# Attention and experts on eight cores: masks in 32-row pieces, reciprocals in PSUM, two low parts moved to VectorE, new orders

## The chip, the cores and the metric

The kernel runs on the eight cores of one Trainium2 chip. Each core computes 512 of the 4096 tokens on its own; the cores exchange nothing. The metric is the device time of the slowest core in microseconds (us). Each core has a TensorE (matrix products, results in PSUM), a VectorE, a ScalarE, a GpSimd, and DMA queues, here all issued from SyncE. Each engine takes its instructions in order, and engines wait for each other on semaphores.

## What is computed

The reference is one transformer layer on x of 4 x 1024 x 256, with residuals:

```python
x = x + attn(layernorm(x))      # 16 query heads, 2 key heads, head width 16, a window of 64 keys around each query
x = x + moe(layernorm(x))       # 16 experts of 256x256, the best 6 by softmax, gates made to sum to 1
```

In the attention the scores are q k over the window, softmax over its 64 places, and the sum over v; places outside the sequence count with a key and a value of zero. The result is multiplied by Wo. In the experts each token's output is the sum of x @ W_e times its gate.

## The kernel before

A core has 512 tokens and 32 more at either side (HALO), in four tiles of 128. A unit of attention is a tile and one of the two key heads, so there are eight units, 0 to 7; unit k belongs to tile k // 2. A unit of experts, M(k), is a tile and a pair of experts, 32 in all: six matmuls of 512 columns, since each operand is split in a high and a low part (we_h and we_l, x2_h and x2_l) and three of the four products are kept, each over two chunks of the contraction.

Every engine's program is a loop over a list of tags written out by hand: PE_ORDER, ACT_ORDER, DVE_ORDER (VectorE), POOL_ORDER (GpSimd) and SP_ORDER (the DMA issues). A tag is a kind of step and a number. The kinds that matter here, in the order of the data:

- LA, LV (VectorE), LP (GpSimd, the reciprocal root), LX (VectorE): the first layernorm. T on TensorE and TC on ScalarE (chunk 0: half on VectorE) transpose the result; WQ (ScalarE) and WK (VectorE) lay out weights; w_in lands in two parts, w0 and w1.
- K and Q (TensorE; K and Q copies on VectorE and ScalarE) are the projections, F are matmuls on dummy data that keep TensorE busy.
- S(k): the scores of unit k, 32 matmuls into the PSUM tensor a_ps. S and SM on VectorE take the maximum of each query, MT (TensorE) transposes it, QM (VectorE, L661) puts it into the queries.
- SF(k), L890, writes the mask into a_ps: the selecting matrix ident_b times far, which holds 0 inside the window and -1e30 outside. ST(k), L898, adds the transposed scores. ScalarE's ST (L502) is the exponential; PH (L508) its high part in f16; PL (L438) the low part, prob - prob_h, all eight on GpSimd.
- VT, V2: the values in three parts. PV(k): probabilities times values, into a bank of misc. On VectorE, PV adds three parts (L674) and takes the reciprocal of the denominator into the SBUF tile rden (L676); PD (L683) multiplies.
- OT, WO: transposition and the output product; BO on GpSimd adds the bias to x; WS, WA, XN, X2T: the second layernorm and its transposition; LG, R (ten small steps a tile on VectorE, with RE on ScalarE): the gates. RW splits the router's weight.
- E(e): an expert's weight, high part on ScalarE (L497), low part on VectorE (L642) or GpSimd (L431). M(k) is read out by ScalarE and summed by GpSimd (M, MY), or by VectorE (M); MA joins both. Y writes a tile out.

There is one a_ps, so SF(k) and S(k) wait for the exponential or the maximum of the one ahead of them (wait_a). misc has two banks used in turn by VT, MT, PV, OT, WO, X2T, LG in the order of TensorE; a step waits until the one two places ahead has been read (wait_misc). For PV this is the semaphore o_rec, behind the reciprocal. M uses the two banks of e_ps with K, Q and T, and, after ST(7), six banks in turn. GpSimd builds the masks in step UP, between LP(1) and LP(2): ident_b, four selections on 64-row halves of far, four on 32-row parts of upper_f, which VectorE's S needs as upper.

Of the kernel before, what the change touches and what calls it, by code (L numbers as in the profile page):

```python
# [6 lines left out]
P = 128  # L7
# [3 lines left out]
GROUPS = 2  # L11
HD = DIM // HEADS
# [83 lines left out]
]  # L96
ACT_ORDER = [
# [7 lines left out]
]  # L105
DVE_ORDER = [
# [61 lines left out]
def build(nc, x_in, xr_in, w0_in, w1_in, wo_in, rows_in, ew, out):  # L168
    with ExitStack() as ctx:
# [24 lines left out]
        hot = sb("hot", [P, P], F32R)  # L194
        ident = sb("ident", [P, P], F32)
        ident_b = sb("ident_b", [P, P], BF16)
        far = sb("far", [P, P], BF16)
        upper = sb("upper", [P, PER_GROUP, QB], U8)
        upper_f = sb("upper_f", [P, PER_GROUP, QB], BF16)
        expo = sb("expo", [P, 8], F32)  # L200
# [89 lines left out]
        def heads_out(k, w):  # L290

            return misc_bank(("PV", k))[:, 0:PER_TILE * PAIRS * w].rearrange("p (a w) -> p a w", w=w)
# [723 lines left out]
```

## Time and profile before

The median of three runs is 102.22 us (101.97 to 102.22). The profiled execution took 102.05 us.

| of the profiled execution, slowest core | |
|---|---|
| its own time, and the span from first to last instruction | 102.05 us, 100.0 us |
| spans of the eight cores | 98.6 to 100.0 us |
| TensorE busy | 91.1 us (91%), 903 matmuls |
| VectorE busy | 68.6 us (69%), 213 instructions |
| GpSimd busy | 61.0 us (61%), 70 instructions |
| ScalarE busy | 49.4 us (49%), 104 instructions |
| chain that ended last, by engine | TensorE 60%, VectorE 14%, issue 7%, ScalarE 7%, GpSimd 6%, DMA 2% |
| granted TensorE clock | 0.999 of full speed |

The busy time of an engine is the time in which it had an instruction under way. Matmuls overlap, so the duration of one is longer than its distance from the next; the prediction goes by distances of starts. The chain is followed back from the last instruction, at each step to what released it. Seven of the ten slices of 10 us have TensorE busy at over 9.2 us.

### The profile page before, as it was taken

To read this page: it belongs to the slowest core of one execution; us is meant where nothing else is said; L and a number is where in the kernel's file an instruction comes from. 1 tells how busy PE (TensorE), PEld (TensorE's weight loads), DVE (VectorE), ACT (ScalarE), POOL (GpSimd) and SP (SyncE) were. 2 spreads that over 40 slices of the span, in tenths; PEclk is the share of its full clock that TensorE was granted. 3 is DMA by queue.
4 is the path that set the end of the run, shared out by engine and by line. 5 is a ranking of instruction groups with operands and counts; after the bars stand their busy time and mean duration, and the time that the engine had idled before them with its cause. 6 is when DMAs were issued, how large, how long until landed. Compare 5 with 4: busy or idle time off the path is not lost.

```text
span 100.0 us, 2536 instructions; the slowest of 8 cores (98.6 to 100.0 us)
## 1 busy us (share of the span) xinstructions
PE 91.1 (91%) x903; PEld 71.0 (71%) x903; DVE 68.6 (69%) x213; ACT 49.4 (49%) x104; POOL 61.0 (61%) x70
## 2 busy tenths in 40 slices
PE   5979887999979979999999999999989999999950
PEld 4748674777747747786788888888758888888840
DVE  5377597408982997988599992915478975855681
ACT  5003577899379969403987565110233470064200
POOL 6557470089959946990405799998554578005920
PEclk9999999999999999999999999999999999999999
DMA  2999997337427000000000000000000000000031
GB/s 61 142 262 243 315 308 285 67 148 216 118 95 216 0 3 7 0 7 0 0 0 10 0 0 0 0 0 0 0 0 0 7 0 0 0 27 26 0 105 52
DMA packets 3035, 6.80 MB, mean 68 GB/s; under 512 B 336, under 2 KB 1616, under 8 KB 3024
## 3 DMA queue, kind: packets, MB, share of 16 engines
q1 hardware_dynamic: 3024, 6.65, 23.2%
q8 instruction: 7, 0.11, 0.4%
q14 instruction: 4, 0.03, 0.1%
HBM read 6.12 MB, written 0.52 MB: 66 GB/s over the span
## 4 chain that ended last, share of the span: by engine, by line
PE 60%; DVE 14%; issue 7%; ACT 7%; POOL 6%; DMA 2%; DVEq 0%; POOLq 0%
PE a_ps L953 27%; PE e_ps L953 16%; PE a_ps L898 3%; PE misc L927 3%; POOL rstd L424 3%; DMA xh<-x_in 2%; ACT we_h L497 2%; ACT prob_h L508 2%; ACT prob L502 2%; POOL upper_f L418 2%; DVE o L683 2%; PE a_ps L876 2%; PE misc L921 2%; DVE qm L661 2%; DVE acc L735 1%
## 5 line engine op out<-in xcount | busy, mean ns | idle before, releaser
L438 POOL TENSOR_TENSOR prob_l<-prob,prob_h 128x1024 f16<-128x1024 f32 x8 | 17.4, 2184 | 5.9 <-ACT prob_h L508 5.8
L953 PE MATMUL a_ps<-we_h,x_h 128*128 128x512 f32 x40 | 16.4, 410 | 0.0
L953 PE MATMUL a_ps<-we_h,x_l 128*128 128x512 f32 x40 | 15.8, 395 | 0.0
L953 PE MATMUL a_ps<-we_l,x_h 128*128 128x512 f32 x40 | 15.7, 394 | 0.0
L449 POOL TENSOR_TENSOR acc_p<-acc_p,tmp 128x512 f32<-128x512 f32 x8 | 10.4, 1296 | 4.3 <-ACT tmp L536 3.9
L431 POOL TENSOR_TENSOR we_l<-we_raw,we_h 128x512 fp32r<-128x512 f32 x8 | 10.7, 1340 | 3.7 <-ACT we_h L497 3.7
L735 DVE SCALAR_TENSOR_TENSOR acc<-a_ps,gate,acc 128x256 f32<-128x256 f32 x18 | 8.7, 482 | 2.7 <-PE a_ps L953 2.3
L502 ACT ACTIVATE prob<-a_ps 128x1024 f32<-128x1024 f32 x8 | 8.2, 1023 | 4.5 <-PE a_ps L898 4.4
L449 POOL TENSOR_TENSOR acc_p<-tmp 128x512 f32<-128x512 f32 x4 | 5.2, 1299 | 8.5 <-ACT tmp L536 8.4
L536 ACT ACTIVATE tmp<-e_ps,gate 128x256 f32<-128x256 f32 x15 | 6.3, 471 | 7.3 <-POOL acc_p L449 6.7
L497 ACT ACTIVATE we_h<-we_raw 128x512 fp32r<-128x512 f32 x16 | 9.2, 634 | 0.0
L953 PE MATMUL e_ps<-we_h,x_h 128*128 128x512 f32 x22 | 9.2, 418 | 0.0
L953 PEld LDWEIGHTS a_ps<-we_h,x_l 128*128 128x128 f32 x40 | 7.5, 188 | 1.7
L953 PE MATMUL e_ps<-we_h,x_l 128*128 128x512 f32 x22 | 8.7, 395 | 0.0
L953 PE MATMUL e_ps<-we_l,x_h 128*128 128x512 f32 x22 | 8.7, 394 | 0.0
L953 PEld LDWEIGHTS a_ps<-we_l,x_h 128*128 128x128 f32 x40 | 7.5, 189 | 1.5
L953 PEld LDWEIGHTS a_ps<-we_h,x_h 128*128 128x128 f32 x40 | 7.5, 188 | 1.5
L508 ACT ACTIVATE prob_h<-prob 128x1024 f16<-128x1024 f32 x8 | 8.5, 1057 | 0.1
L859 PE MATMUL e_ps<-xT,wq 128*128 128x128 f32 (+1 forms) x48 | 8.3, 316 | 0.0
L647 DVE COPY_PREDICATED a_ps<-upper,a_ps 128x256 f32<-128x256 uint8 x8 | 3.4, 424 | 5.6 <-PE a_ps L876 5.5
L859 PEld LDWEIGHTS e_ps<-xT,wq 128*128 128x128 f32 x48 | 6.7, 191 | 0.7
L642 DVE TENSOR_TENSOR we_l<-we_raw,we_h 128x512 fp32r<-128x512 f32 x8 | 6.9, 878 | 0.0
(138 smaller groups left out, 199.5 us busy)
## 6 DMA issues: line engine op xcount, KB each, us to landing
we_raw<-ew SPq DMA_DIRECT2D x8, 512.0 KB, 5.3
x<-xr_in SPq DMA_DIRECT2D x1, 512.0 KB, 11.3
out<-y SPq DMA_DIRECT2D x4, 128.0 KB, 1.8
xh<-x_in SPq DMA_DIRECT2D x3, 128.0 KB, 3.5
xh<-x_in SPq DMA_DIRECT2D x1, 256.0 KB, 5.3
wo<-wo_in SPq DMA_DIRECT2D x1, 256.0 KB, 10.6
w<-w_in SPq DMA_DIRECT2D x1, 195.5 KB, 4.6
w<-w_in SPq DMA_DIRECT2D x1, 144.0 KB, 4.7
```

The lines of the kernel that those rows point to most:

```text
L431: nc.gpsimd.tensor_tensor(we_l[:, k], we_raw[:, k], we_h[:, k].bitcast(F32), ALU.subtract).then_inc(e_low_pool, 1)
L438: nc.gpsimd.tensor_tensor(prob_l2[:, k % 2], prob2[:, k % 2], prob_h2[:, k % 2], ALU.subtract).then_inc(pl_pool, 1)
L449: nc.gpsimd.tensor_tensor(acc_p[:, :], tmp[:, 0, :] if a == 1 else acc_p[:, :], tmp[:, a % 2, :], ALU.add).then_inc(p_seq, 1)
L497: nc.scalar.activation(we_h[:, k], we_raw[:, k], ACT.Copy).then_inc(e_high, 1)
L502: nc.scalar.activation(prob2[:, k % 2].rearrange("p (s b n) -> p b s n", s=PER_TILE, b=RG), a_ps[:, :, 0:PER_TILE * P].rearrange("p b (s n ...
L508: nc.scalar.activation(prob_h2[:, k % 2], prob2[:, k % 2], ACT.Copy).then_inc(ph_done, 1)
L536: last = nc.scalar.activation(dst, unit_bank(k, h), ACT.Copy, scale=scale)
L642: nc.vector.tensor_tensor(we_l[:, k], we_raw[:, k], we_h[:, k].bitcast(F32), ALU.subtract).then_inc(e_low_dve, 1)
L647: nc.vector.copy_predicated(both[:, :, :, 0:QB], upper[:, :, :].rearrange("p (b s) n -> p b s n", b=RG), both[:, :, :, WINDOW:KEYS]).then_ ...
L735: nc.vector.scalar_tensor_tensor(out=dst, in0=unit_bank(k, h), scalar=scale, in1=before, op0=ALU.mult, op1=ALU.add).then_inc(acc_seq, 1)
L859: last = nc.tensor.matmul(eb[:, i * n:(i + 1) * n], wq[:, g, kc, j * P:(j + 1) * P], xT[:, kc, HALF + toks.start:HALF + toks.stop], start= ...
L953: last = nc.tensor.matmul(eb, x[:, c, toks], w[:, 2 * g:2 * g + 2, c, :], start=(n == 0), stop=(n == len(parts) - 1))
```

## The change

The diff does four things.

1. The mask: far becomes [128, 2, 128], one 128-column matrix for each half h of the queries of a 64-token piece, in each of four 32-row groups. SF makes eight matmuls of 32 rows and 128 columns where it made four of 64 rows and 256 columns. GpSimd's selections on far become eight of 32x256 (two for each row group) and a step of their own, UP(1), behind LP(3) with a semaphore far_up; UP(0) keeps ident_b and upper_f. SF waits for far_up.
2. The reciprocals are written into the PSUM bank of the PV that they belong to, behind its results, and PD reads them there. Since the bank is then read by PD, the step two places on waits for PD (o_done) in place of the reciprocal. rden goes; a tile spare, not used, takes its place.
3. PL(6) and PL(7) leave POOL_ORDER and stand in DVE_ORDER, behind R(18); the code for PL on VectorE was there.
4. The four orders are new; SP_ORDER is not touched. On TensorE, S(2) and S(3) now stand ahead of SF(1), S(4) ahead of SF(3); VT(2) and VT(3) stand together; M(3), M(0), M(1) are the first expert units, and LG(1) is behind M(1). On ScalarE WQ(1) is first and TC(0) third. The low parts E stay where they were, the even ones with VectorE and the odd ones with GpSimd, in other places of the lists. The lists below are cut after the part that the prediction speaks of.

```diff
 POOL_ORDER = [
-    ("LP", 0), ("LP", 1), ("UP", 0), ("LP", 2), ("LP", 3), ("E", 3), ("V2", 0), ("PL", 0), ("PL", 1), ("E", 1), ("BO", 1), ("BO", 2), ("BO", 0),
-    ("V2", 1), ("PL", 2), ("PL", 3), ("E", 11), ("WA", 0), ("PL", 4), ("V2", 2), ("PL", 5), ("E", 5), ("WA", 1), ("E", 13), ("WA", 2), ("E", 9), ("M",
...
+    ("LP", 0), ("LP", 1), ("UP", 0), ("LP", 2), ("LP", 3), ("UP", 1), ("V2", 0), ("E", 7), ("PL", 0), ("E", 1), ("PL", 1), ("BO", 0), ("E", 3), ("V2",
+    1), ("PL", 2), ("BO", 1), ("PL", 3), ("V2", 2), ("WA", 0), ("PL", 4), ("PL", 5), ("WA", 1), ("E", 9), ("BO", 2), ("E", 5), ("BO", 3), ("E", 11),
+    ("WA", 2), ("E", 13), ("M", 1), ("M", 2), ("M", 4), ("MY", 0), ("M", 9), ("V2", 3), ("M", 10), ("M", 12), ("MY", 1), ("E", 15), ("WA", 3), ("M",
+    17), ("M", 18), ("M", 20), ("MY", 2), ("M", 25), ("M", 26), ("M", 28), ("MY", 3),
 ]
 ACT_ORDER = [
-    ("TC", 0), ("WQ", 0), ("WQ", 1), ("Q", 0), ("Q", 1), ("TC", 1), ("E", 3), ("E", 1), ("E", 2), ("RW", 0), ("VT", 0), ("Q", 2), ("E", 5), ("TC", 2),
...
+    ("WQ", 1), ("WQ", 0), ("TC", 0), ("Q", 0), ("Q", 1), ("TC", 1), ("E", 0), ("TC", 2), ("E", 2), ("VT", 0), ("Q", 2), ("E", 4), ("ST", 0), ("V2",
+    0), ("E", 7), ("Q", 3), ("PH", 0), ("E", 6), ("Q", 4), ("VT", 1), ("E", 1), ("Q", 5), ("RW", 0), ("ST", 1), ("PH", 1), ("ST", 2), ("VT", 2), ("E",
+    3), ("Q", 6), ("V2", 1), ("PH", 2), ("V2", 2), ("Q", 7), ("VT", 3), ("ST", 3), ("V2", 3), ("OT", 0), ("PH", 3), ("E", 12), ("E", 9), ("ST", 4),
+    ("PH", 4), ("ST", 5), ("X2T", 0), ("E", 5), ("OT", 1), ("PH", 5), ("E", 8), ("E", 14), ("E", 15), ("E", 11), ("E", 10), ("E", 13), ("ST", 6),
+    ("OT", 2), ("RE", 0), ("ST", 7), ("X2T", 1), ("PH", 7), ("PH", 6), ("M", 0), ("M", 1), ("RE", 1), ("M", 2), ("M", 4), ("M", 8), ("X2T", 2), ("M",
+    9), ("M", 10), ("M", 12), ("RE", 2), ("OT", 3), ("M", 16), ("M", 17), ("X2T", 3), ("M", 18), ("RE", 3), ("M", 20), ("M", 24), ("M", 25), ("M",
+    26), ("M", 28),
 ]
 DVE_ORDER = [
-    ("LA", 0), ("LV", 0), ("LA", 1), ("LV", 1), ("LX", 0), ("LX", 1), ("WK", 0), ("EX", 0), ("TC", 0), ("LA", 2), ("LA", 4), ("K", 0), ("LV", 2),
-    ("UP", 0), ("LX", 2), ("LA", 3), ("S", 0), ("LV", 3), ("SM", 0), ("LX", 3), ("LX", 4), ("S", 1), ("K", 1), ("SM", 1), ("VT", 0), ("QM", 0), ("QM",
-    1), ("E", 2), ("S", 2), ("SM", 2), ("PV", 0), ("S", 3), ("SM", 3), ("QM", 2), ("K", 2), ("VT", 1), ("PD", 0), ("E", 0), ("QM", 3), ("RW", 0),
-    ("PV", 1), ("VT", 2), ("PD", 1), ("S", 4), ("SM", 4), ("WO", 0), ("PV", 2), ("S", 5), ("SM", 5), ("QM", 4), ("WS", 0), ("PD", 2), ("WA", 0),
-    ("PV", 3), ("PD", 3), ("XN", 0), ("QM", 5), ("E", 4), ("E", 10), ("X2T", 0), ("WO", 1), ("WS", 1), ("S", 6), ("SM", 6), ("LG", 0), ("WA", 1),
...
+    ("LA", 0), ("LV", 0), ("LA", 1), ("LV", 1), ("LX", 0), ("EX", 0), ("LX", 1), ("LA", 2), ("TC", 0), ("LV", 2), ("WK", 0), ("LA", 4), ("LA", 3),
+    ("LV", 3), ("LX", 2), ("K", 0), ("UP", 0), ("LX", 4), ("LX", 3), ("S", 0), ("SM", 0), ("S", 1), ("SM", 1), ("QM", 0), ("VT", 0), ("K", 1), ("E",
+    0), ("E", 4), ("S", 2), ("SM", 2), ("QM", 1), ("S", 3), ("SM", 3), ("QM", 2), ("VT", 1), ("E", 2), ("QM", 3), ("K", 2), ("PV", 0), ("PD", 0),
+    ("VT", 2), ("S", 4), ("SM", 4), ("PV", 1), ("PD", 1), ("VT", 3), ("QM", 4), ("S", 5), ("SM", 5), ("WO", 0), ("RW", 0), ("WS", 0), ("PV", 2),
+    ("PD", 2), ("WA", 0), ("QM", 5), ("PV", 3), ("PD", 3), ("XN", 0), ("E", 6), ("X2T", 0), ("S", 6), ("SM", 6), ("LG", 0), ("WO", 1), ("S", 7),
+    ("SM", 7), ("QM", 6), ("R", 0), ("PV", 4), ("WS", 1), ("PD", 4), ("WA", 1), ("R", 1), ("PV", 5), ("R", 2), ("PD", 5), ("R", 3), ("QM", 7), ("XN",
+    1), ("E", 8), ("R", 4), ("E", 12), ("WO", 2), ("WS", 2), ("X2T", 1), ("LG", 1), ("R", 5), ("R", 6), ("R", 10), ("WA", 2), ("R", 11), ("R", 7),
+    ("R", 8), ("R", 12), ("R", 9), ("E", 10), ("XN", 2), ("R", 13), ("M", 3), ("R", 14), ("R", 15), ("R", 16), ("R", 17), ("R", 18), ("PL", 7), ("PL",
+    6), ("R", 19), ("M", 11), ("M", 6), ("X2T", 2), ("M", 5), ("LG", 2), ("M", 13), ("PV", 6), ("PD", 6), ("R", 20), ("R", 21), ("PV", 7), ("PD", 7),
...
 ]
 PE_ORDER = [
-    ("T", 0), ("F", 14), ("F", 15), ("F", 16), ("K", 0), ("Q", 0), ("Q", 1), ("S", 0), ("T", 1), ("VT", 0), ("K", 1), ("S", 1), ("Q", 2), ("MT", 0),
-    ("T", 2), ("SF", 0), ("ST", 0), ("MT", 1), ("Q", 3), ("SF", 1), ("ST", 1), ("Q", 6), ("Q", 5), ("S", 2), ("Q", 4), ("PV", 0), ("S", 3), ("VT", 1),
-    ("MT", 2), ("K", 2), ("SF", 2), ("ST", 2), ("MT", 3), ("PV", 1), ("VT", 2), ("SF", 3), ("ST", 3), ("OT", 0), ("Q", 7), ("S", 4), ("WO", 0), ("PV",
-    2), ("S", 5), ("F", 17), ("MT", 4), ("F", 18), ("PV", 3), ("SF", 4), ("ST", 4), ("MT", 5), ("OT", 1), ("SF", 5), ("X2T", 0), ("ST", 5), ("WO", 1),
-    ("LG", 0), ("S", 6), ("M", 1), ("PV", 4), ("S", 7), ("MT", 6), ("M", 5), ("VT", 3), ("SF", 6), ("PV", 5), ("ST", 6), ("MT", 7), ("X2T", 1), ("OT",
-    2), ("SF", 7), ("ST", 7), ("LG", 1), ("WO", 2), ("M", 0), ("M", 2), ("M", 6), ("M", 8), ("M", 9), ("M", 4), ("M", 13), ("M", 3), ("M", 11), ("M",
...
+    ("T", 0), ("F", 14), ("F", 15), ("F", 16), ("Q", 0), ("K", 0), ("Q", 1), ("S", 0), ("T", 1), ("T", 2), ("K", 1), ("S", 1), ("VT", 0), ("MT", 0),
+    ("Q", 2), ("SF", 0), ("ST", 0), ("MT", 1), ("Q", 3), ("S", 2), ("VT", 1), ("Q", 4), ("S", 3), ("MT", 2), ("Q", 5), ("SF", 1), ("ST", 1), ("MT",
+    3), ("K", 2), ("PV", 0), ("SF", 2), ("ST", 2), ("Q", 6), ("VT", 2), ("VT", 3), ("S", 4), ("Q", 7), ("PV", 1), ("SF", 3), ("ST", 3), ("OT", 0),
+    ("MT", 4), ("S", 5), ("WO", 0), ("PV", 2), ("SF", 4), ("ST", 4), ("F", 17), ("MT", 5), ("PV", 3), ("SF", 5), ("ST", 5), ("F", 18), ("X2T", 0),
+    ("OT", 1), ("S", 6), ("LG", 0), ("WO", 1), ("S", 7), ("MT", 6), ("PV", 4), ("M", 3), ("SF", 6), ("PV", 5), ("ST", 6), ("MT", 7), ("M", 0), ("SF",
+    7), ("OT", 2), ("ST", 7), ("X2T", 1), ("WO", 2), ("M", 1), ("LG", 1), ("M", 2), ("M", 4), ("M", 11), ("M", 8), ("M", 10), ("M", 9), ("M", 6),
...
 ]
...
-        far = sb("far", [P, P], BF16)
+        far = sb("far", [P, SUB // QB, P], BF16)
...
-        rden = sb("rden", [P, 2, PER_TILE * PAIRS], F32)
...
-        ones_up, ident_up, masks_up, upper_up = sem("ones_up"), sem("ident_up"), sem("masks_up"), sem("upper_up")
+        ones_up, ident_up, masks_up, far_up, upper_up = sem("ones_up"), sem("ident_up"), sem("masks_up"), sem("far_up"), sem("upper_up")
...
+        def inverses(k):
+            return misc_bank(("PV", k))[:, PER_TILE * PAIRS * VW:PER_TILE * PAIRS * (VW + 1)]
...
-            nc.gpsimd.memset(far[:, :], 0.0).then_inc(ones_up, 1)
+            nc.gpsimd.memset(far[:, :, :], 0.0).then_inc(ones_up, 1)
...
-                if kind == "UP":
+                if kind == "UP" and k == 0:
...
-                    for r in range(2):
-                        part = far[r * SUB:(r + 1) * SUB, :]
+                    for r in range(RG):
...
-                        nc.gpsimd.affine_select(out=part, in_=part, compare_op=ALU.is_ge, fill=FAR, base=0,
-                                                pattern=[[1, P]], channel_multiplier=-1).then_inc(masks_up, 1)
-                    for r in range(2):
-                        part = far[r * SUB:(r + 1) * SUB, :]
-                        pool.wait_ge(masks_up, 3 + r)
-                        nc.gpsimd.affine_select(out=part, in_=part, compare_op=ALU.is_ge, fill=FAR, base=WINDOW - 1,
-                                                pattern=[[-1, P]], channel_multiplier=1).then_inc(masks_up, 1)
-                    for r in range(RG):
-                        pool.wait_ge(masks_up, 5 + r)
...
-                    pool.wait_ge(masks_up, 5 + RG)
+                    pool.wait_ge(masks_up, 1 + RG)
+                if kind == "UP" and k == 1:
+                    for r in range(RG):
+                        if r > 0:
+                            pool.wait_ge(far_up, r)
+                        part = far[grp(r), :, :]
+                        nc.gpsimd.affine_select(out=part, in_=part, compare_op=ALU.is_ge, fill=FAR, base=0,
+                                                pattern=[[-QB, SUB // QB], [1, P]], channel_multiplier=-1).then_inc(far_up, 1)
+                    for r in range(RG):
+                        part = far[grp(r), :, :]
+                        pool.wait_ge(far_up, RG + r)
+                        nc.gpsimd.affine_select(out=part, in_=part, compare_op=ALU.is_ge, fill=FAR, base=WINDOW - 1,
+                                                pattern=[[QB, SUB // QB], [-1, P]], channel_multiplier=1).then_inc(far_up, 1)
+                    pool.wait_ge(far_up, 2 * RG)
...
                 if kind == "UP":
-                    dve.wait_ge(masks_up, 5 + RG)
+                    dve.wait_ge(masks_up, 1 + RG)
...
-                        nc.vector.reciprocal(rden[:, k % 2, :], heads_out(k, HD + 1)[:, :, HD]).then_inc(o_rec, 1)
+                        nc.vector.reciprocal(inverses(k), heads_out(k, HD + 1)[:, :, HD]).then_inc(o_rec, 1)
...
-                        nc.vector.reciprocal(rden[:, k % 2, :], part[:, :, 3 * HD]).then_inc(o_rec, 1)
+                        nc.vector.reciprocal(inverses(k), part[:, :, 3 * HD]).then_inc(o_rec, 1)
...
-                                            rden[:, k % 2, :].rearrange("p (s a b) -> p s a b", s=PER_TILE, b=1).broadcast_to([P, PER_TILE, PAIRS, HD]),
+                                            inverses(k).rearrange("p (s a b) -> p s a b", s=PER_TILE, b=1).broadcast_to([P, PER_TILE, PAIRS, HD]),
...
                 if kind == "MT":
...
                 if kind == "PV":
-                    if last[1] // GROUPS in WHOLE:
-                        pe.wait_ge(o_done, nth(DVE_ORDER, ("PD", last[1])))
-                    else:
-                        pe.wait_ge(o_rec, nth(DVE_ORDER, last))
+                    pe.wait_ge(o_done, nth(DVE_ORDER, ("PD", last[1])))
...
                 if kind == "SF":
...
-                    pe.wait_ge(masks_up, 5)
-                    for b in range(RG):
-                        half = slice(b % 2 * SUB, (b % 2 + 1) * SUB)
-                        one = ident_b[half, half].rearrange("p (s n) -> p s n", s=1).broadcast_to([SUB, PER_TILE * SETS, SUB])
-                        nc.tensor.matmul(a_ps[:, b, 0:PER_TILE * P], far[half, :], one, start=True, stop=False)
+                    pe.wait_ge(far_up, 2 * RG)
+                    for h in range(SUB // QB):
+                        for b in range(RG):
+                            cols = a_ps[:, b, 0:PER_TILE * P].rearrange("p (a n) -> p a n", n=SUB)[:, :, h * QB:(h + 1) * QB]
+                            one = ident_b[grp(b), grp(b)].rearrange("p (a n) -> p a n", a=1).broadcast_to([QB, PER_TILE * SETS, QB])
+                            nc.tensor.matmul(cols, far[grp(b), h, :], one, start=(h == 0), stop=False)
...
```

## Rows read from the trace of the kernel before

**Rows 1.** TensorE's list of waits; columns: us in total, times, us of the longest.

```profile
PE misc L921 <- DVE o L683: 1.1, 2, 0.7
...
PE e_ps L841 <- DVE kst L632: 0.5, 1, 0.5
PE e_ps L841 <- DVE xn L611: 0.4, 1, 0.4
```

**Rows 2.** Timeline, GpSimd, start; columns: start us, us, engine line operation, [idle before <-releaser].

```profile
6.88 0.73 POOL L408 TENSOR_SCALAR_AFFINE_SELECT far<-far 64x128 bf16<-64x128 bf16 x2
...
8.54 1.96 POOL L418 TENSOR_SCALAR_AFFINE_SELECT upper_f<-upper_f 32x256 bf16<-32x256 bf16 x4
```

**Rows 3.** Timeline, TensorE, up to M(2); starts less starts give the distances.

```profile
8.03 1.10 PE L848 MATMUL e_ps<-xT,wk 128*128 128x256 f32 x4
...
16.95 0.73 PE L898 MATMUL a_ps<-qm,kst 32*128 32x128 f32 x16
...
19.19 0.73 PE L898 MATMUL a_ps<-qm,kst 32*128 32x128 f32 x16
19.85 1.99 PE L859 MATMUL e_ps<-xT,wq 128*128 128x256 f32 x8
...
23.26 0.19 PE L915 MATMUL misc<-v,prob_h 128*128 128x49 bf16 x1
...
23.75 0.59 PE L876 MATMUL a_ps<-kst,q 32*64 32x96 f32 x32
24.27 0.44 PE L866 MATMUL misc<-ident,kst 128*128 128x128 f32 x2
...
25.09 0.92 PE L848 MATMUL e_ps<-xT,wk 128*128 128x192 f32 x4
...
28.78 0.39 PE L890 MATMUL a_ps<-ident_b,far 64*128 64x256 bf16 x4
29.10 0.73 PE L898 MATMUL a_ps<-qm,kst 32*128 32x128 f32 x16
...
31.02 0.59 PE L876 MATMUL a_ps<-kst,q 32*64 32x96 f32 x32
...
51.87 0.40 PE L953 MATMUL a_ps<-we_h,x_h 128*128 128x512 f32 x1
```

**Rows 4.** Timeline, ScalarE: WQ, and exp and PH of unit 0.

```profile
7.74 0.73 ACT L464 ACTIVATE wq<-w 128x256 f32<-128x256 f32 x2
...
17.74 1.03 ACT L502 ACTIVATE prob<-a_ps 128x1024 f32<-128x1024 f32 x1 [0.48 <-PE a_ps L898]
18.80 1.06 ACT L508 ACTIVATE prob_h<-prob 128x1024 f16<-128x1024 f32 x1
```

**Rows 5.** View of tile w: the second issue, and times to landing.

```profile
L364 SPq DMA_DIRECT2D w<-w_in x1: 429/429/429, 2.6 to 2.6; - x1
...
DMA to landing us min/median/max: 4.6/4.7/4.7
```

**Rows 6.** Timeline, VectorE: E, RW, PV(2), XN(2), PD(7).

```profile
18.42 0.68 DVE L642 TENSOR_TENSOR we_l<-we_raw,we_h 128x512 fp32r<-128x512 f32 x1
...
28.27 0.38 DVE L620 TENSOR_TENSOR rw<-w,rw 128x32 fp32r<-128x32 f32 x1
...
33.11 0.55 DVE L674 TENSOR_REDUCE osum<-misc 128x128 f32<-128x384 f32 x1
...
54.80 0.88 DVE L703 TENSOR_SCALAR xn<-x,mv,rstd 128x256 f32<-128x256 f32 x1
...
73.91 1.04 DVE L683 TENSOR_TENSOR o<-osum,rden 128x128 f32<-128x128 f32 x1
```

**Rows 7.** Timeline, GpSimd: three BO, two PL, one E.

```profile
26.00 2.60 POOL L435 TENSOR_TENSOR x<-x,rows 128x256 f32<-128x256 f32 x3
...
30.13 4.28 POOL L438 TENSOR_TENSOR prob_l<-prob,prob_h 128x1024 f16<-128x1024 f32 x2 [1.26 <-ACT prob_h L508]
...
54.22 1.30 POOL L431 TENSOR_TENSOR we_l<-we_raw,we_h 128x512 fp32r<-128x512 f32 x1
```

More of the change, by code:

```diff
@@ L221, in build @@
         osum = sb("osum", [P, 2, PER_TILE * PAIRS, HD], F32)
-        rden = sb("rden", [P, 2, PER_TILE * PAIRS], F32)
+        spare = sb("spare", [P, 8], F32)
         o = sb("o", [P, 2, PER_TILE, GROUPS, PAIRS, HD], F32)
```

25 rows, old and new, of tables (ACT_ORDER, DVE_ORDER, PE_ORDER, POOL_ORDER) are left out of this document.

## The prediction

> **What bounds the kernel now.** I read the page first: TensorE is busy 91% of the span, and every other engine has gaps. Then I read TensorE's list of waits: the waits that cost time are short ones for VectorE, 1.1 us in two waits of OT for PD, 0.5 for K(1)'s kst, 0.4 for the third row tile's xn [rows 1]. Last I read the timelines: from M(0) on TensorE runs the expert units back to back but for one OT wait (0.4 of the 1.1). So TensorE is the bound, and this change can pay in three ways: less work on TensorE, fewer waits there before M(2), which starts at 51.87 [rows 3] with three expert units done in both orders, and no OT wait after that. What each step costs on TensorE is the distance of starts [rows 3]: ST 0.66 (19.19 to 19.85), PV 0.49 and S 0.52 (from 23.26 to 23.75 to 24.27), SF 0.32 (28.78 to 29.10), a large Q 0.96 (19.85 to 23.26 is three of them and an S); VT and MT are some 0.3 each (0.82 for the pair up to K(2), a short wait in it); K(2) is 0.92 with its drain.
>
> **The front.** GpSimd's mask work stands ahead of LP(2): the far halves take from 6.88 to 8.54, the upper masks to 10.50 [rows 2]. After it LP(2) comes some 1.7 us earlier, and the far masks, now eight selections, follow LP(3). An upper selection of 32x256 takes 0.49 (1.96 for four) [rows 2], so eight take 3.9 to 4.1, against 1.7 now. By the walk below they end at 14.9, while SF(0) asks for them at 15.4: hidden, with 0.5 to spare; were that gone, each 0.1 later would cost 0.1.
> Against this, ScalarE now does WQ(1) ahead of TC(0). w1 is issued at 2.6 and lands 4.7 later, 7.3 [rows 5]; two WQ are 0.73 [rows 4], so TC(0), which now stands ahead of both, starts at 8.1, and the first projection on TensorE at 8.6, not 8.03 [rows 3]. From 8.03 to ST(0) at 16.95 are 8.92 us [rows 3]. At the distances above (and some 0.9 for K(0) and each small Q, 0.5 for K(1), 0.85 for both T) the eleven steps between are 7.1 of work, so 1.8 are waits, the 0.5 and 0.4 of [rows 1] the longest. With LP(2) early, and T(1) and T(2) side by side behind S(0), I find all but 0.1 of them covered: ST(0) at 8.6 + 7.1 = 15.65 with a cheaper SF. **-1.3.**
>
> **SF in eight pieces.** Four 64-row products of 256 columns become eight 32-row ones of 128; no such operation is in the trace. Neighbours: an S issues 32 32-row products in 0.52, an ST 16 in 0.66 [rows 3]. Eight at these rates are 0.13 to 0.33, against 0.32: from 0.19 saved to 0.01 lost. I take 0.20, between the two and nearer to S, since both are short: 0.12 saved, seven times more (SF(0) is in the front): **-0.85**; ends -1.35 and +0.1.
> The Trainium skill, TensorEngine Tiling (Array Packing), Key Properties, says that a change of tiling mode drains TensorE; the new SF has ST's mode, so one drain a unit would go. By that SF would lie near the low end, 0.13, and the time 0.5 lower; no row separates the drain.
>
> **Reciprocals in PSUM.** The trace has no reciprocal into PSUM and no PD that reads it. The nearest row is PV's reduction, which reads 384 elements out of PSUM in 0.55 [rows 6]; 128 can't add more than a third of that, 0.2, and PD's own reads of SBUF fall away by no more: -0.2 to +0.2 of VectorE time a unit, and I take 0. The bank of PV is held until PD, some 0.3 us longer; behind it stand MT, OT or PV two banks on, and behind those all of TensorE. In the walk this costs only where VectorE itself is late (below). PD with a PSUM input should lose its wait for GpSimd (the mechanism is two parts down; PD(7) took 1.04 at 73.91 [rows 6]), and with it OT(3)'s, 0.4 of the 1.1 [rows 1]: **-0.45.**
>
> **PL(6), PL(7) on VectorE.** A 128x512 subtraction there takes 0.68 [rows 6], so 1024 elements take 1.0 to 1.4 (half of its time fixed, or none); GpSimd takes 2.14 (4.28 for two) [rows 7]. They stand between R(18) and R(19), far ahead of PV(6): at worst the pair waits for two GpSimd sums and holds M(11), M(13) by 0.5. Taken at nothing, since TensorE has six banks of M queued there.
>
> **The new orders, and what is late next.** VectorE and GpSimd exclude each other in some operations. RW, two small SBUF inputs, started at 28.27 and took 0.38, ending 0.05 behind the three BO that ran from 26.00 to 28.60; XN started at 54.80 and took 0.88, ending behind an E that ran until 55.52 [rows 6, 7].
> The Trainium skill, SBUF — State Buffer, Who interferes with whom, has the rule: a VectorE instruction with two SBUF inputs, or in a two-port mode, and a GpSimd one that reads SBUF share a port pair, and the one that issues first blocks the other to its end. The two rows agree. By it a moved RW or XN may meet a PL.
> I follow both engines from ST(1)'s start, s. GpSimd: ScalarE begins exp 0.79 after an ST's start (16.95 to 17.74), exp and PH take 1.06 apiece [rows 3, 4], so PL(1) begins at s + 3.0; behind it PL 2.14, BO 0.87, E 1.3, PL 2.14, BO 0.87 [rows 7] are 7.3, and a V2 between them some 0.2 (64 elements, where BO's 256 take 0.87), so PL(3) begins at s + 10.5, or 0.1 less as starts overlap. TensorE: ST, MT, K(2), PV, SF, ST, Q, VT, VT, S, Q, PV, SF are 6.9 to 7.0; exp ends 1.9 after ST(3) starts; from an S to the VectorE instruction behind WO are 2.1 (31.02 to 33.11) [rows 3, 6]. So RW comes at s + 10.9 to 11.0: 0.4 to 0.6 **after** PL(3) has started. It then waits to PL(3)'s end, 1.6 us, and WS, PV(2), PD(2), WA(0), QM(5) wait behind it. PV(3) needs PD(2)'s bank: 1.55 of standing TensorE, where PL(3) alone would leave 0.3. WA(0) being late, GpSimd goes from it straight into PL(4); XN(0) needs WA(0), finds PL(4) running, and ends behind it: X2T(0) stands 1.5. LG(0) stands another 0.15. **+3.2.**
> Elsewhere: the wait of VT(2) for QM(3), ahead of SF(3) at 28.78 [rows 3], goes with the early VT: -0.65. New waits at OT(0) (for VT(3)'s bank) and S(5) (for exp of ST(3)): +0.7. The other OT wait, 0.7 [rows 1], is replaced by the X2T(0) one: -0.7. Short waits of now around PV(3) and OT(1), -0.35, and between S(7) and M(2), -0.45, find VectorE earlier. ScalarE and the loads hide: EL(4) is released by the second MT, earlier than now.
> Sum: -1.3 - 0.85 - 0.45 + 3.2 - 0.65 + 0.7 - 0.7 - 0.35 - 0.45 = -0.85. The profiled execution took 102.05, its span 100.0; 102.05 - 0.85 = 101.2. The median, 102.22, lies 0.17 above it, less than I can resolve. **101.2.**
>
> **Rivals.**
> (a) VectorE comes first. If SF is at its low end and Q a little shorter, RW makes the 0.4 to 0.6 and runs ahead of PL(3); XN(0) then comes 0.3 or so behind PL(4), which waits for PH(4). With XN(0) alone caught (stand 1.8), 2.5 of the 3.2 go and 1.8 return: 100.5; with neither, 98.7. For it: the margins are of the size of my errors. Against: both sides of the race start from the same ST(1).
> (b) Slower: LG(1). After WA(1), GpSimd has E(9), BO(2), E(5), BO(3), E(11) without a gap, and VectorE needs XN(1), E(8), R(4), E(12), all with SBUF inputs, ahead of WO(2), WS(2), X2T(1), on which LG(1) waits, right behind M(1). If the engines take turns, each of the four waits for a 0.87 or 1.3: 2.7 us more where 1.7 are free; LG(1) stands 1.0 and M(13), through the gates and M(11), 0.45: 101.2 + 1.45 = 102.65. It decides as soon as more than 1.7 us of turns are lost; if VectorE keeps going from E(8) to the next, nothing is lost. The rows show VectorE slipping in between two BO, not two VectorE instructions against a waiting GpSimd.
> (c) SF isn't cheaper (its high end) and the rest is as forecast: 102.15, no change.
>
> **How the numbers follow.** Forecast 40% (its own range 100.7 to 101.8), (a) 27%, (b) 23% (102.3 to 103.3), (c) 10%. About 0.3%, 0.3 us, is what a measurement here tells from no change. Faster: nearly all of the forecast and (a), 0.64; within: (c) and edges, 0.12; slower: (b) and a little more, 0.24. Leaving a tenth at each end: 98.9 to 102.9.
>
> **What would show it.** ST(0) near 15.7 (front); SF to ST near 0.2; PD never above 0.4; RW over 1 us long, ending with PL(3), and XN(0) ending with PL(4) (forecast), or both 0.2 and 0.4 (a); a TensorE wait at LG(1) for X2T(1) (b). A wait of SF(0) for GpSimd, or of M(7) for E(14) or E(15), would make it wrong in ways not priced here.

## The result, and the profile after

The changed kernel takes 107.54 us (median of four, 107.31 to 107.65), the kernel before 102.14 (four, 101.97 to 102.22): a ratio of 1.053, 95% interval 1.0505 to 1.0551. It is slower by 5.4 us; 101.2 was forecast, and the range ended at 102.9. The profiled execution took 107.31, its span 105.2. The ratios here and below leave out executions over 1.5% above the fastest of their kernel, or with the cores of one die slower than those of the other.

The page's slices of the span come first: busy tenths of TensorE, and the clock granted to it, in 40 slices of 2.6 us.

```profile
PE   5998999999987559999998999779999999999970
...
PEclk9999999999999955559999999999999999999999
```

The row of the kernel before is all nines in the clock. Here four slices, the 15th to the 18th, stand at five, and in the 14th and 15th TensorE is half idle. Windows of 1 us, of another core with the same span, say it with numbers (behind the window its width, then PE, PEld, DVE, ACT, POOL busy, granted clock, DMA share, GB/s):

```profile
34.00:35.00 1.00, 0.00 (x0) 0.00 (x0) 1.00 (x4) 0.97 (x2) 0.38 (x2) 1.00 0.00 0
36.00:37.00 1.00, 1.00 (x27) 0.77 (x25) 0.93 (x5) 0.00 (x0) 1.00 (x2) 0.77 0.00 0
40.00:41.00 1.00, 1.00 (x34) 0.78 (x27) 0.47 (x2) 1.00 (x3) 0.00 (x0) 0.50 0.00 0
47.00:48.00 1.00, 1.00 (x17) 0.49 (x16) 0.56 (x4) 0.00 (x0) 0.47 (x1) 1.00 0.00 0
```

From about 36.5 to 46.8 TensorE runs at 0.50, 1.2 GHz in place of 2.4. It is called busy at 1.00 in 40 to 41: a busy share does not show the clock. Each of the eight cores has such a stretch in this execution. What TensorE waited for (us in total, times, the longest):

```profile
PE misc L921 <- DVE o L691: 1.9, 1, 1.9
PE a_ps L959 <- DVE acc L743: 1.1, 1, 1.1
...
PE misc L938 <- DVE xn L711: 1.0, 1, 1.0
PE misc L946 <- DVE x_l L715: 0.6, 1, 0.6
PE misc L927 <- DVE rv L645: 0.5, 1, 0.5
PE e_ps L864 <- ACT xT L480: 0.5, 1, 0.5
```

OT's wait of [rows 1] for o, 1.1 in two, is gone. One of 1.9 (PV(3), for the bank of PD(2)), 1.1 at M(13), 1.0 at X2T(0), 0.6 at LG(1), 0.5 at OT(0) and 0.5 at the first Q are new. VectorE's timeline gives the reasons:

```profile
32.28 1.89 DVE L628 TENSOR_TENSOR rw<-w,rw 128x32 fp32r<-128x32 f32 x1
...
36.99 1.56 DVE L711 TENSOR_SCALAR xn<-x,mv,rstd 128x256 f32<-128x256 f32 x1
...
63.25 3.44 DVE L673 TENSOR_TENSOR prob_l<-prob,prob_h 128x1024 f16<-128x1024 f32 x2
...
77.01 0.29 DVE L691 TENSOR_TENSOR o<-osum,misc 128x128 f32<-128x128 f32 x1
```

GpSimd's timeline beside the first two:

```profile
31.98 2.14 POOL L446 TENSOR_TENSOR prob_l<-prob,prob_h 128x1024 f16<-128x1024 f32 x1
...
36.27 2.13 POOL L446 TENSOR_TENSOR prob_l<-prob,prob_h 128x1024 f16<-128x1024 f32 x1
```

RW, 0.38 before [rows 6], takes 1.89 and ends 0.05 behind PL(3) (34.17 and 34.12); XN(0) takes 1.56 and ends 0.15 behind PL(4). PD(7) fell from 1.04 [rows 6] to 0.29. And SF and ST on TensorE:

```profile
28.24 0.29 PE L896 MATMUL a_ps<-ident_b,far 32*128 32x128 bf16 x8
28.36 0.67 PE L904 MATMUL a_ps<-qm,kst 32*128 32x128 f32 x16
...
35.46 0.20 PE L921 MATMUL misc<-v,prob_h 128*128 128x49 bf16 x1 [1.86 <-DVE o L691]
...
38.70 0.66 PE L938 MATMUL misc<-ident,xn 128*128 128x128 f32 x2 [1.00 <-DVE xn L711]
```

SF to ST is 0.12, where it was 0.32 [rows 3]. The fall at 36.5 comes 1.1 behind PV(3)'s stand; X2T(0)'s stand, from 37.70, lies already in the half clock. On cores 0 and 7 the fall, at 37.2, comes within X2T(0)'s stand.

### The profile page after: what moved, and what is told of

It reads as the page before. It is cut to its first block, busy times and chain, and to the rows that moved or that the text cites. A ratio compares the mean times of both kernels' runs of the same rounds, so it can differ in the third digit from the quotient of the medians.

```text
span 105.2 us, 2609 instructions; the slowest of 8 cores (102.9 to 105.2 us)
## 1 busy us (share of the span) xinstructions
PE 94.9 (90%) x935; PEld 73.6 (70%) x935; DVE 77.5 (74%) x215; ACT 49.2 (47%) x104; POOL 60.2 (57%) x72
## 4 chain that ended last, share of the span: by engine, by line
PE 59%; DVE 23%; issue 8%; DMA 5%; SPq 2%; ACT 1%; DVEq 0%
PE a_ps L959 18%; PE e_ps L959 11%; PE e_ps L864 6%; PE a_ps L881 5%; DMA w<-w_in 5%; DVE xn L711 3%; PE misc L933 3%; DVE le L577 2%; DVE prob_l L673 2%; DVE acc L743 2%; PE e_ps L853 2%; DVE we_l L650 2%; PE misc L921 2%; PE misc L887 2%; PE a_ps L904 2%
## 5 line engine op out<-in xcount | busy, mean ns | idle before, releaser
L457 POOL TENSOR_TENSOR acc_p<-acc_p,tmp 128x512 f32<-128x512 f32 x8 | 12.0, 1500 | 6.6 <-ACT tmp L544 6.1
L446 POOL TENSOR_TENSOR prob_l<-prob,prob_h 128x1024 f16<-128x1024 f32 x6 | 12.8, 2132 | 4.3 <-ACT prob_h L516 4.3
L449 POOL TENSOR_TENSOR rstd<-ve,expo 128x1 f32<-128x1 f32 x4 | 2.3, 582 | 15.1 <-DVE ve L706 15.1
L743 DVE SCALAR_TENSOR_TENSOR acc<-a_ps,gate,acc 128x256 f32<-128x256 f32 x17 | 8.1, 482 | 2.4 <-PE a_ps L959 2.0
L544 ACT ACTIVATE tmp<-a_ps,gate 128x256 f32<-128x256 f32 x17 | 7.1, 473 | 3.1 <-POOL acc_p L457 2.9
L837 PE MATMUL misc<-hot 128*128 128x512 f32 x16 | 7.0, 592 | 1.1 <-DVE hot L549 1.1
```

Source lines behind the costliest of these rows:

```text
L446: nc.gpsimd.tensor_tensor(prob_l2[:, k % 2], prob2[:, k % 2], prob_h2[:, k % 2], ALU.subtract).then_inc(pl_pool, 1)
L457: nc.gpsimd.tensor_tensor(acc_p[:, :], tmp[:, 0, :] if a == 1 else acc_p[:, :], tmp[:, a % 2, :], ALU.add).then_inc(p_seq, 1)
L544: last = nc.scalar.activation(dst, unit_bank(k, h), ACT.Copy, scale=scale)
L743: nc.vector.scalar_tensor_tensor(out=dst, in0=unit_bank(k, h), scalar=scale, in1=before, op0=ALU.mult, op1=ALU.add).then_inc(acc_seq, 1)
L837: nc.tensor.matmul(next_bank(n_step), hot[:, :], ones, start=True, stop=True)
```

## The experiments

Theory: two VectorE instructions, RW(0) and XN(0), wait out a PL of GpSimd; TensorE stands behind each, and behind that standing its clock falls to half. Rivals: the clock falls for another reason, or the fall costs nothing. An order's diff shows neighbours only. Each ratio is against runs of the kernel before on the same chip.

**RW early.** Only the RW(0) tags move.

```diff
 DVE: ("E", 4), +("RW", 0), ("S", 2) ...   ("WO", 0), -("RW", 0), ("WS", 0)
 ACT: ("E", 0), +("RW", 0), ("TC", 2) ...  ("Q", 5), -("RW", 0), ("ST", 1)
```

> The changed kernel with one tag moved: RW(0) on VectorE (the reduction of the router's gates of the first row tile) from behind PD(1)'s late place to right behind E(4), on ScalarE RW(0) behind E(0), so that it runs before PL(3) begins on GpSimd. Theory (the locks: RW waits out PL(3), TensorE stands 1.9 us at PV(3), and the clock granted to it falls to one half behind that): RW takes about 0.2 to 0.4, the wait of PV(3) for o falls from 1.86 to 0.3 or less, and the clock stays at 1.00 unless XN(0)'s stand behind PL(4) is enough by itself. Time 101.5 to 103.0 if the clock stays (107.3 less 1.6 of standing, less some 3.5 to 4.5 of slow clock); 105 to 106 if the clock still falls. Rival (the clock falls for another reason, such as the order of the work ahead of ST(3), and the stand is only a by-product): the half clock stays from about 36 to 46, and the time is 105.5 to 106.

RW(0) is the split of the router's weight, no reduction of gates. 106.05 (ratio 1.035, 1.031 to 1.039). RW takes 0.18. The wait of PV(3) falls to 0.65, for PL(3) itself, and not to 0.3; XN(0) is still caught (1.72), TensorE stands 1.67 at X2T(0), and the clock falls again behind that:

```profile
37.00:38.00 1.00, 0.00 (x0) 0.00 (x0) 1.00 (x2) 0.06 (x1) 0.76 (x1) 1.00 0.00 0
39.00:40.00 1.00, 0.71 (x25) 0.55 (x6) 0.96 (x3) 1.00 (x3) 0.00 (x0) 0.80 0.00 0
42.00:43.00 1.00, 1.00 (x33) 0.65 (x32) 0.42 (x1) 1.00 (x3) 0.83 (x1) 0.50 0.00 0
47.00:48.00 1.00, 1.00 (x37) 0.91 (x32) 0.33 (x1) 0.00 (x0) 1.00 (x1) 1.00 0.00 0
```

Undoing one of two locks gives back 1.5 of the 5.4. It does not say yet whether the standing brings the fall.

**The same stands, TensorE busy.** Nine matmuls on dummy data, written to a bank that nobody reads yet.

```diff
 PE: ("MT", 5), +5 dummy 128x512 matmuls, ("PV", 3) ... ("F", 18), +4 dummies, ("X2T", 0)
```

> The changed kernel with nine more 128x512 matmuls on TensorE, whose result nobody reads: five ahead of PV(3), four ahead of X2T(0). VectorE's and GpSimd's orders stay, so RW still waits out PL(3) and XN(0) still waits out PL(4); TensorE only isn't idle meanwhile. Theory (the standing costs 3 us or so by itself, and the halved clock behind it the rest): the clock stays at 1.00, RW still takes about 1.9, and the time is 102.5 to 104.0. Rival (the clock falls for a reason that has nothing to do with TensorE's standing): the half clock stays and the time is 107 to 109, since the fillers then cost at half clock. Third (the clock's fall costs nothing, as the stretch is bound by VectorE and GpSimd): clock at 1.00 and time still near 107.3.

103.57 (1.011, 1.008 to 1.014). RW still takes 1.89 and XN(0) 1.58; the clock stays, though 0.69 of the stand at PV(3) and 0.55 of that at X2T(0) are left. The same windows as above:

```profile
34.00:35.00 1.00, 1.00 (x5) 0.53 (x3) 1.00 (x3) 0.97 (x2) 0.67 (x2) 1.00 0.00 0
36.00:37.00 1.00, 1.00 (x37) 0.86 (x33) 0.96 (x3) 0.00 (x0) 0.95 (x2) 1.00 0.00 0
40.00:41.00 1.00, 0.71 (x21) 0.60 (x6) 0.97 (x3) 1.00 (x3) 0.00 (x0) 1.00 0.00 0
47.00:48.00 1.00, 1.00 (x12) 0.50 (x11) 1.00 (x3) 0.23 (x1) 1.00 (x2) 1.00 0.00 0
```

PV(3) starts at 35.46 in the changed kernel and 35.74 here; M(2) at 56.01 and 52.23. Between the two 20.55 became 16.49. So the halved clock cost some 4 us, and what TensorE did in the stands decides it: no other engine's order differs. Both rivals fall.

**One lock, put into the kernel before.**

```diff
 DVE: ("QM", 3), -("RW", 0), ("PV", 1) ...  ("WO", 0), +("RW", 0), ("PV", 2)
```

> The kernel before with one tag moved: RW(0) on VectorE from behind QM(3) to behind WO(0), where PL(3) is running on GpSimd by the trace (from 31.0 to 33.1). Theory: RW takes 1.0 to 1.9 in place of 0.38 and ends with PL(3); PV(2)'s and PV(3)'s reductions come 1 to 1.5 later and TensorE stands that long; 102.2 + 0.6 to 1.5 without a fall of the clock, that is 102.8 to 103.7; with it 105 to 107.5. Rival (VectorE does not wait for GpSimd there; the long RW of the changed kernel has another cause): RW stays below 0.5, no new wait, time within 0.3 of 102.15.

103.25 (1.009, 1.006 to 1.011), clock 1.00. VectorE, and GpSimd's two PL until 34.08:

```profile
32.80 1.34 DVE L621 TENSOR_TENSOR rw<-w,rw 128x32 fp32r<-128x32 f32 x1
```

```profile
29.81 4.27 POOL L439 TENSOR_TENSOR prob_l<-prob,prob_h 128x1024 f16<-128x1024 f32 x2 [1.27 <-ACT prob_h L509]
```

One tag's place makes RW 0.38 or 1.34. The new stand is 0.85 and the time 0.9 longer: with no fall behind it, this lock cost its own length.

**The mask part alone,** with the kernel before's orders.

```diff
 POOL: ("LP", 2), +("UP", 1), ("LP", 3)
```

> The kernel before, with its orders, and the mask part of the change alone: the far masks as eight 32-row selections placed behind LP(2) on GpSimd, and SF in eight pieces of 32 rows. The reciprocals stay in SBUF, VectorE's and GpSimd's orders stay, PL(6) and PL(7) stay on GpSimd. Theory (SF at the pitch that the changed kernel shows, 0.12 in place of 0.32, seven or eight times): 1.0 to 1.6 faster, 100.5 to 101.2, the clock at 1.00. Rival (SF's gain is hidden by VectorE and GpSimd, whose reductions then end last): 101.8 to 102.3. Rival (eight selections on GpSimd hold up SF(0) or LP(3)): 102.5 to 103.

105.81 (1.035, 1.030 to 1.040): a miss, by the place chosen for UP(1). GpSimd's eight selections run from 10.79 to 15.0, LP(3) behind them, and TensorE stands 2.83 at K(1). The clock is 0.50 from about 17.4 to 24.3, in quite another stage:

```profile
16.00:17.00 1.00, 0.00 (x0) 0.00 (x0) 1.00 (x1) 0.24 (x1) 1.00 (x1) 1.00 0.61 222
...
20.00:21.00 1.00, 1.00 (x15) 0.78 (x8) 0.00 (x0) 0.42 (x1) 0.26 (x1) 0.50 0.00 0
```

**Both locks undone.** RW early as above, and XN(0) ahead of PV(3).

```diff
 DVE: ("QM", 5), +("XN", 0), ("PV", 3), ("PD", 3), -("XN", 0), ("E", 6)
```

> The changed kernel with both caught VectorE instructions moved: RW(0) early as in the run before, and XN(0) ahead of PV(3) in VectorE's order, so that it starts when WA(0)'s rstd is there and before PL(4). No work is removed. Theory: XN(0) takes 0.4 to 0.6, the 1.7 us stand at X2T(0) goes, a stand of some 0.65 at PV(3) (for PL(3)) is left, and the clock stays at 1.00 throughout; against the run with the dummy matmuls, which stands or fills 1.9 and 1.5 there, 2.7 us less: 100.3 to 101.5. Rival (the clock falls for another reason than a long stand): half clock for some 7 us and 104 to 105. Rival (the next wait takes the stand's place, at OT(1) or LG(0)): 101.5 to 103 at full clock.

104.53 (1.019, 1.011 to 1.026). XN(0) takes 0.41 and X2T(0) waits for nothing, but a third lock comes up: E(6), next in VectorE's order, now meets PL(4), takes 1.75 and holds x_l, and TensorE stands 1.1 at LG(0). M(13) still stands 1.1 to 1.2.

```profile
35.73 1.75 DVE L650 TENSOR_TENSOR we_l<-we_raw,we_h 128x512 fp32r<-128x512 f32 x1
```

The theory missed: the clock still fell on six of the eight cores, on the slowest from 38.2 to 45.0, right behind the stand at LG(0). The time lies where the first rival had it, and this run alone cannot refute that rival; the two runs on E(6) below can.

**PL(7) and PL(6) later,** on top of that.

```diff
 DVE: ("R", 18), -("PL", 7), -("PL", 6), ("R", 19) ... ("M", 5), +("PL", 7), +("PL", 6), ("LG", 2)
```

> The run before, with PL(7) and PL(6) on VectorE moved from ahead of R(19) and four evictions (M(11), M(6), X2T(2), M(5)) to behind M(5). Theory (the two subtractions, 3.4 us of VectorE with the turns they lose to GpSimd, hold the gates and M(11), and so M(13) on TensorE by 1.1): the wait of M(13) goes, 0.9 to 1.2 us faster than without the move, 99.2 to 100.4. Rival (M(13)'s wait comes from the gates being late by themselves, or the time is bound by GpSimd's sums): within 0.3 of the run without the move.

103.21, with single executions from 101.34 to 104.76: 1.3 below the run before, and above the forecast. The wait of M(13) is gone. One execution's cores explain the spread:

```profile
core 0: 97.3 us, clock 1.000
core 1: 98.4 us, clock 1.000
core 2: 100.6 us, clock 0.983
core 3: 99.2 us, clock 0.983
core 4: 101.5 us, clock 0.960
core 5: 98.3 us, clock 0.993
core 6: 97.3 us, clock 1.000
core 7: 99.4 us, clock 0.983
```

The same program, with a stand of 1.06 to 1.09 at LG(0) (1.32 on core 2), keeps its clock until the last microseconds on cores 0, 1, 5 and 6 and loses it on 2, 3, 4 and 7. The next run's profiled execution shows it too: with 1.07 to 1.09 there, cores 0, 1, 4 and 6 lose it and 3, 5 and 7 keep it; core 2, with 1.32, loses it. The kernel's time is that of its slowest core, so one core that falls is enough. No ratio is given, since the executions spread too far for one.

**E(9), BO(2) ahead of WA(1) on GpSimd.**

> The run before, with E(9) and BO(2) on GpSimd moved ahead of WA(1), into a gap in which GpSimd waits for the variance of the second row tile, so that less of its work lies beside XN(1), E(8), R(4) and E(12) on VectorE. Theory (turns lost there hold X2T(1) and LG(1) by 0.3 to 0.8): E(8) below 1.0, TensorE's waits at LG(1) shrink, 0.2 to 0.7 faster than without the move. Rival (TensorE has enough queued there): no difference. Third (WA(1) behind E(9) and BO(2) makes XN(1) later): 0.2 to 0.6 slower.

102.21 (0.998, 0.993 to 1.002). On the cores at full clock E(8) takes 1.22 with and without it, where below 1.0 was forecast, and they span 97.2 to 98.0, as 97.3 to 98.4 without: no difference that the falls don't cover.

**E(6) behind X2T(0),** on top of all that.

```diff
 DVE: ("PD", 3), -("E", 6), ("X2T", 0), +("E", 6), ("S", 6)
```

> The run with RW(0), XN(0), PL(6), PL(7), E(9) and BO(2) moved, and one more: E(6) on VectorE from ahead of X2T(0) to behind it. In that run E(6) took 1.76 behind PL(4) and held X2T(0)'s low part, so that TensorE stood 1.1 at LG(0); behind that stand the clock fell on five of the eight cores and stayed on three, whose spans were 97.2 to 98.0. Theory (a stand of 1.1 us there is enough for the fall on some cores; without it none falls): the wait at LG(0) is below 0.4, the clock is 1.00 on every core until the last microseconds, spans of 96 to 97, 98.2 to 99.3. Rival (the fall comes from the stands further ahead, at PV(3) 0.65 or OT(0) 0.5, which stay): some cores still fall, 100.5 to 102.5.

99.92 (0.978, 0.976 to 0.980), 2.2% faster than the kernel before, and the lowest median of all; the estimate was 0.6 too low. E(6) takes 0.68. TensorE's waits, and two of the cores (the clock below 1.000 comes behind the last matmul):

```profile
PE misc L921 <- POOL prob_l L446: 0.7, 1, 0.7
PE e_ps L864 <- ACT xT L480: 0.6, 1, 0.6
PE misc L927 <- DVE rv L645: 0.5, 1, 0.5
PE misc L846 <- DVE xn L619: 0.3, 1, 0.3
PE misc L946 <- DVE x_l L715: 0.2, 1, 0.2
```

```profile
core 0: 96.8 us, clock 0.994
core 1: 97.4 us, clock 1.000
```

The stands of 0.7 at PV(3) and 0.5 at OT(0) are still there and no core falls: they alone did not bring it, and the rival of this run falls.

**E(6) in its old place, TensorE busy:** dummies, two ahead of PV(3) and four ahead of LG(0).

> The same earlier run, E(6) in its old place, with six dummy matmuls on TensorE: two ahead of PV(3) and four ahead of LG(0), beside the stands of 0.65 and 1.1. No other engine's order differs. Theory (standing brings the fall, not the order of the work): clock 1.00 on every core, spans of 97.2 to 98, 99.3 to 100.2. Rival (some cores fall whatever TensorE does there): 101.5 to 102.5, with the clock below 1 on several cores.

100.37 (0.982, 0.980 to 0.984), clock 1.00 until the work's end on all cores. The dummies keep the clock as the moved tag does; the moved tag is 0.4 faster still.

**The front's first tags put back.**

> The run with E(6) moved, and the first tags of the front put back: ScalarE does TC(0) ahead of WQ(1) and WQ(0), TensorE K(0) ahead of Q(0). Theory (the first projection waits for ScalarE's copy of xT behind two WQ, which wait for a load, 0.5 to 1.1 on several cores): K(0) starts near 8.0 and the span of those cores is 0.3 to 0.6 shorter: 0.2 to 0.5 faster than without. Rival (Q(0) then waits for WQ instead, the front ends where it did): within 0.2.

100.24 (0.981, 0.979 to 0.983): not faster than without (0.978, 0.976 to 0.980), where 0.2 to 0.5 was forecast. The wait for xT goes, and on the slowest core a Q stands 0.98 for kst in its place.

**The mask part placed better, and then the reciprocals too.**

```diff
 POOL: ("LP", 3), +("UP", 1), ("E", 3)
 DVE:  +("LA", 3), +("LV", 3), ("UP", 0)
 with the reciprocals: PD(0), PD(1), PD(2), PD(4) right behind their PV
```

> The kernel before with the mask part alone, placed better than in the first try: the eight far selections behind LP(3) on GpSimd, not ahead of it, and LA(3) and LV(3) ahead of UP(0) on VectorE so that LP(3) doesn't wait. The reciprocals, PL(6), PL(7) and all other orders as before. In the first try LP(3) came 3.6 us late behind the selections, TensorE stood 2.8 us at K(1) and the clock fell to half behind that. Theory: no such stand, clock at 1.00, SF to ST 0.12 in place of 0.32: 100.6 to 101.4. Rival (the SF gain is not on the path once past ST(0)): 101.8 to 102.4. Rival (SF(0) waits for the selections by up to 1 us): 101.5 to 102.5.

101.0 (0.987, 0.982 to 0.992): the mask part is worth 1.3 of 102.3. That is not the cheaper SF alone: SF(0) already starts at 16.12 in place of 16.49, from the new front. From SF to ST the eight units together take 2.1 in place of 3.6, and some of it is lost again, as at VT(2), whose wait grew from 0.65 to 0.90.

> The kernel before with the mask part as in its second try (101.0), and the reciprocals in PSUM: PD multiplies by an operand in PSUM, and PD(0), PD(1), PD(2), PD(4) stand right behind their PV on VectorE, since the bank is held until PD. PL(6) and PL(7) stay on GpSimd. Theory (a PD with one SBUF input no longer waits for GpSimd; PD(7) took 1.04, and with it OT(3) stood 0.4): PD at 0.3 throughout, the wait at OT(3) goes, 0.4 to 0.8 faster than the mask alone: 100.2 to 100.6. Rival (the bank that is held longer costs as much at VT(1) or MT(2)): 100.8 to 101.5.

100.14 (0.980, 0.978 to 0.981): 0.7% more. OT(3)'s wait of 0.7 and VT(2)'s of 0.9 are gone. The longest of eight PD, by VectorE's view of tile o (ns, min/median/max), without and with:

```profile
L691 DVE TENSOR_TENSOR o<-osum,rden x8: 280/323/1283, 25.8 to 72.4; 128x128 f32<-128x128 f32 x8
```

```profile
L691 DVE TENSOR_TENSOR o<-osum,misc x8: 286/288/289, 23.6 to 72.3; 128x128 f32<-128x128 f32 x8
```

The share of the reciprocals and that of PD's new places were not separated. This kernel, with PL(6) and PL(7) on GpSimd and all but a few tags of the old orders, is within the noise of the fastest run (0.980 against 0.978): no run shows a gain from the new orders or from PL on VectorE.

## Why the prediction was wrong

- **The failed step is the one on the new orders, in the price of the locks, 3.2.** The mechanism was there as told: RW ends with PL(3), XN(0) with PL(4), PV(3) stands 1.86 (1.55 forecast), X2T(0) 1.00 (1.5 forecast, and 1.46 on the two cores whose clock was still full as it began); LG(0) has no wait in the list (0.15). That is 2.9. But the step let TensorE go on at full clock behind the stands, as it does everywhere in the kernel before. It ran 10 us at half clock; by the run with dummies that is 3.7 (107.31 less 103.57 in the profiled executions). No term, rival or bound held it, and so the range ended 4.4 below the lowest run.
- **PL(6), PL(7), taken at nothing, was mis-sized.** 1.0 to 1.4 each was right where VectorE gets in first (1.22 and 1.33 in the fastest kernel, where GpSimd waits instead: a V2 beside them takes 1.31, elsewhere 0.32); in the changed kernel the two took 3.44 beside two GpSimd sums, gates and M(11) came late, and M(13) stood 1.15 where 0.5 was the worst case.
- **Rival (b) came beside the forecast, not in its place.** E(8) took 1.21, R(4) 1.24, XN(1) 1.52, and LG(1) stood 0.62 (1.0 priced). The M(13) wait that it priced at 0.45 goes when PL(6) and PL(7) move, so they, not the turns, hold M(13).
- **The front:** ST(0) starts at 16.05, -0.9 in place of -1.3. The first Q stands 0.48 for ScalarE's xT (1.2 in the run with nine dummies).
- **SF was cheaper than its low end:** 0.12, so 0.20 saved where 0.12 was taken. The Trainium skill, TensorEngine Tiling (Array Packing), Key Properties, lets one drain go with the change of mode; the pitch agrees with the low end, 0.13, though no run here shows the drain itself.
- **The reciprocals were right:** PD 0.27 to 0.29 throughout, OT(3) waits no longer. The wait for VT(2) left TensorE's list and OT(0)'s came (0.5); S(5)'s isn't in it.

In the sum: 101.2 forecast, 3.7 for the clock, 2.4 for the rest. With the dummies M(2) starts at 52.23, where the forecast's terms ahead of it give 51.87 - 0.4 = 51.5: 0.8 of the 2.4. From M(2) on 1.6 is lost, 1.15 of it at M(13); the last 0.4 was not traced.

The Trainium skill, SBUF — State Buffer, Who interferes with whom, held at each place looked at: RW, E and the two PL (two SBUF inputs) and XN wait out a GpSimd instruction (1.89, 1.75, 3.44 and 1.56), and PD with one operand in PSUM doesn't (PD(3), 36.79 to 37.08, takes 0.29 within PL(4)). The Trainium skill, TensorE: Matmul & The Clock Gate, What's actually happening, says that TensorE's clock takes one of two levels by how busy it has been; the traces agree, 1.00 and 0.50 and a mean only in the microsecond of a change.

## What to carry to other kernels

Where a stand of TensorE is forecast, its price is the stand and, behind it, perhaps microseconds at half clock: read the granted clock beside every wait, and keep a few matmuls on dummy data (five took 1.41 us here) as the test of it. When an order is changed, look at each VectorE instruction with SBUF inputs against what GpSimd runs then: in this case a lock moved on from RW to XN to E as each was freed, and moving five tags of VectorE, one of ScalarE and two of GpSimd turned 5% slower into 2% faster, GpSimd's two without a share that could be seen. The time of eight cores is that of the slowest, so one core whose clock falls sets it.

## What the runs showed of the hardware

- The granted clock fell behind a stand of 1.86, behind two of 0.65 and 1.67, and within one of 2.83; it stayed behind two of 0.85 and 0.8. With 0.65 and 1.1 it fell on some cores and stayed on others in one execution of one program. It came back after 3.4 to 10.2 us. What decides between cores was not settled.
- Where TensorE was given dummy matmuls in the same stands, no core's clock fell before its last matmul had ended, in two pairs of kernels.
- Eight 32-row products of 128 columns take 0.12 to the next start, four 64-row ones of 256 columns 0.32.
- A reciprocal written to PSUM takes 0.20, and a product of VectorE that reads it there 0.29, as from SBUF (0.28 at the least).
